# Weighing the values of four heads in one piece instead of three, behind the transposes of the row maxima

## The diff under test

The three pieces of a unit's weighing, in the middle ticks of three heads in a row (4u+4, 4u+5, 4u+6), become one piece in the middle tick of head 4u+5. The transposes of the maxima go from the last tick of head 4u-4 to the middle tick of head 4u-3, directly ahead of the weighing of the unit two before; what takes them out and sends them moves to the last tick of that head. Taking out, turning and dividing the outputs come one head earlier. The splitting of the maxima on GpSimd stays where it was. `pv_mm` counts units in place of pieces.

```diff
-        WEIGH_AT = UNIT
-        TAKE_AT = WEIGH_AT + NB - 1
-        TURN_AT = WEIGH_AT + NB
+        ROWS_AT = MAX_AT + 1
+        WEIGH_AT = UNIT + 1
+        TAKE_AT = WEIGH_AT
+        TURN_AT = WEIGH_AT + 1
         NORM_AT = TURN_AT + 1
-        AHEAD = (TURN_AT - MAX_AT) // UNIT
+        AHEAD = (TURN_AT - ROWS_AT) // UNIT
...
-                    u = starts(n, MAX_AT) if n is not None and b == NB - 1 else None
+                    u = starts(n, ROWS_AT) if n is not None and b == NB - 1 else None
...
-                        act.wait_ge(pv_mm, NB * ((k - PRING) // UNIT) + b + 1)
+                        act.wait_ge(pv_mm, (k - PRING) // UNIT + 1)
...
-                    act.wait_ge(pv_mm, NB * (u + 1))
+                    act.wait_ge(pv_mm, u + 1)
...
-                        if (u := starts(n, MAX_AT)) is not None:
+                        if (u := starts(n, ROWS_AT)) is not None:
                             max_rows(u)
...
-                def weigh(u, b):
+                def weigh(u):
...
-                    if b == 0 and u % (NH // UNIT) == 0:
+                    if u % (NH // UNIT) == 0:
                         pe.wait_ge(*took("v", a))
-                    pe.wait_ge(cut, NB * (UNIT * u + UNIT - 1) + b + 1)
-                    if b == 0 and u:
+                    pe.wait_ge(cut, NB * UNIT * (u + 1))
+                    if u:
                         pe.wait_ge(pv_sb, u)
-                    for _, kt, size, at in BANKS[b]:
-                        at += PROB_AT[b]
-                        for j in range(UNIT):
-                            ins = mm(bank(PV, T - size, T, 32 * j, 32 * j + HD + 1), vaug[a % 2][:, kt, h + j, :],
-                                     prob[:, (UNIT * u + j) % PRING, at:at + size], b == 0, b == NB - 1)
+                    for b in range(NB):
+                        for _, kt, size, at in BANKS[b]:
+                            at += PROB_AT[b]
+                            for j in range(UNIT):
+                                ins = mm(bank(PV, T - size, T, 32 * j, 32 * j + HD + 1), vaug[a % 2][:, kt, h + j, :],
+                                         prob[:, (UNIT * u + j) % PRING, at:at + size], b == 0, b == NB - 1)
                     ins.then_inc(pv_mm, 1)
...
                     if n is not None and b == 1:
-                        for part in range(NB):
-                            if (u := starts(n, WEIGH_AT + part)) is not None:
-                                weigh(u, part)
+                        if (u := starts(n, ROWS_AT)) is not None:
+                            max_rows(u)
+                        if (u := starts(n, WEIGH_AT)) is not None:
+                            weigh(u)
                     if n is not None and b == NB - 1:
-                        if (u := starts(n, MAX_AT)) is not None:
-                            max_rows(u)
                         if (u := starts(n, TURN_AT)) is not None:
                             outputs(u)
```

## What the kernel has to compute

```python
# layer 0 (layer 1 differs in its projections, biases and its blocked causal mask)
attn = jnp.einsum('bhql,bkl->bhqk', q_lat, c_kv) / sqrt(hs)
attn = jnp.where(causal[None, None], attn, -jnp.inf)
attn = jax.nn.softmax(attn, axis=-1)
y_lat = jnp.einsum('bhqk,bkl->bhql', attn, c_kv)
y = jnp.einsum('bhql,hld->bqhd', y_lat, v_eff).reshape(B, T, C)
```

## The kernel as it stood

| | |
|---|---|
| median of the runs | 1556.97 us |
| profiled execution | 1561.93 us, its span 1560.2 us |
| TensorE matmul busy | 1326.6 us (85%) |
| VectorE busy | 931.0 us (60%) |
| ScalarE busy | 711.2 us (46%) |
| GpSimd busy | 559.7 us (36%) |
| matmuls of the weighing (`ps<-prob,vaug`) | 2048 records, 182.3 us busy |
| transposes of the maxima (`ps<-ident_b,qmp`) | 256, 26.0 us busy |
| TensorE's granted clock | 0.924 of full speed |

### Its profile

One profiled execution on the slowest core, in us unless ns is written; L12 is line 12 of the kernel. 1 busy time (PEld: TensorE's weight loads), 2 busy tenths in 40 slices (PEclk: granted clock), 3 DMA queues, 4 the chain that ended last, 5 costly groups with the idle time before them and its releaser, 6 DMA issues.

```text
span 1560.2 us, 25567 instructions
## 1 busy us (share of the span) xinstructions
PE 1326.6 (85%) x8280; PEld 752.5 (48%) x8280; DVE 931.0 (60%) x3688; ACT 711.2 (46%) x1491; POOL 559.7 (36%) x1287
## 2 busy tenths in 40 slices
PE   1878488999999999889999999799998798887885
PEld 1336334654466447544574457443664365433442
DVE  6113254765577547665667556844767477786772
ACT  1222124554455445454455444554546364554553
POOL 1121113442344245343444334333544333334331
PEclk9988788999999999999999999999999999998888
DMA  7000201112020202021121102020211102022000
GB/s 222 17 25 7 73 28 46 47 31 65 14 87 12 82 9 77 20 63 34 35 66 61 34 13 87 11 82 5 64 36 45 52 21 73 19 79 74 23 16 14
DMA packets 49194, 72.97 MB, mean 47 GB/s; under 512 B 7113, under 2 KB 40796, under 8 KB 44454
## 3 DMA queue, kind: packets, MB, share of 16 engines
q1 hardware_dynamic: 41398, 61.72, 13.2%
q10 hardware_dynamic: 3568, 6.22, 1.3%
q0 software_dynamic: 4096, 3.40, 0.8%
HBM read 51.76 MB, written 24.36 MB: 49 GB/s over the span
## 4 chain that ended last, share of the span: by engine, by line
PE 63%; DVE 20%; issue 5%; DMA 3%; ACT 3%; POOL 3%; SPq 1%; POOLq 0%; DVEq 0%; ACTq 0%
PE ps L1158 58%; DVE ps L1124 7%; DVE xn L972 2%; PE ps L1170 2%; DVE stats L957 2%; DMA krep<-k_out 2%; PE ps L1359 1%; DVE dispt L1087 1%; PE ps L1348 1%; DVE mv L960 1%; DVE qmax L1124 1%; POOL sent L766 1%; DMA k_out<-kparts 1%; DVE x L1098 1%; DVE dispt L1095 1%
## 5 line engine op out<-in xcount | busy, mean ns | idle before, releaser
L1124 DVE CUSTOM_DVE_ANT_0 ps<-ps,mask 128x512 f32<-128x512 f32 (+3 forms) x1024 | 487.8, 510 | 316.9 <-PE ps L1158 313.7
L903 ACT ACTIVATE prob<-ps 128x384 f32<-128x384 f32 (+1 forms) x768 | 396.0, 525 | 385.9 <-PE ps L1158 381.8
L797 POOL TENSOR_SCALAR_AFFINE_SELECT prob<-prob 128x128 f32<-128x128 f32 (+1 forms) x768 | 268.9, 355 | 619.9 <-ACT prob L903 615.6
L1158 PE MATMUL ps<-krep,qrep 96*128 96x512 bf16 (+3 forms) x1024 | 284.4, 320 | 101.4 <-DVE qmax L1124 75.5
L1158 PE MATMUL ps<-qrep,krep 99*128 99x512 bf16 (+3 forms) x1024 | 280.2, 316 | 3.8 <-ACT prob L903 3.1
L1158 PEld LDWEIGHTS ps<-krep,qrep 96*128 96x128 bf16 x1024 | 96.1, 100 | 347.6 <-DVE qmax L1124 207.4
L1158 PE MATMUL ps<-dispt,rw_sb 128*128 128x512 f32 x480 | 215.9, 594 | 1.6 <-ACT dispt L832 1.6
L1158 PE MATMUL ps<-prob,vaug 128*9 128x512 f32 (+3 forms) x2048 | 182.3, 453 | 0.6 <-POOL prob L797 0.6
L766 POOL DMA_INDIRECT sent<-xn,to_row x128 | 127.5, 996 | 92.5 <-DVE to_row L1025 51.1
L1124 DVE DVE_READ_ACCUMULATOR2_ANT qmax<- 128x1 f32 x1024 | 144.0, 141 | 0.0
L1158 PEld LDWEIGHTS ps<-dispt,rw_sb 128*128 128x128 f32 x480 | 89.3, 190 | 96.7 <-issue 91.1
(11 more groups left out here) (163 smaller groups left out, 1499.2 us busy)
## 6 DMA issues: line engine op xcount, KB each, us to landing
qrep<-q_out SPq DMA_DIRECT2D x96, 192.0 KB
krep<-k_out SPq DMA_DIRECT2D x96, 192.0 KB
q_out<-qparts SPq DMA_DIRECT2D x16, 384.0 KB, 2.5
k_out<-kparts SPq DMA_DIRECT2D x16, 384.0 KB, 2.5
dispt<-sent SPq DMA_DIRECT2D x16, 342.5 KB, 3.2
ew_sb<-L_ffn_eW ACTq DMA_DIRECT2D x1, 2048.0 KB, 13.0
x<-L_attn_x SPq DMA_DIRECT2D x8, 256.0 KB, 4.9
sent<-xn,to_row POOLq DMA_INDIRECT x128
```

Source lines behind the costliest of these rows:

```text
L797: pool.affine_select(out=v, in_=v, compare_op=ALU.is_ge, fill=0.0, base=0, pattern=blocks_of + [[1, P]], channel_multiplier=-1).then_inc(c ...
L903: act.activation(prob[:, k % PRING, PROB_AT[b]:PROB_TO[b]], bank(B0 + score_bank(k, b), 0, width(b)), ACT.Exp).then_inc(ex, 1)
L1124: ins = dve.tensor_tensor_reduce(out=v, in0=v, in1=mask[:, T - size:T], scale=1.0, scalar=LOWEST, op0=ALU.add, op1=ALU.max, accum_out=qmax ...
L1158: return pe.matmul(o, left, right, start=start, stop=stop, skip_group_check=True)
```

## A guess before measuring

TensorE was taken to set most of the end (63% of the chain, VectorE 20%); 18 us off, plus 2 to 4 saved waiting, less 2 to 4 idling, gave about 19 off: 1538 us, 8 in 10 between 1523 and 1555.

## Timing with the edit

Slower: a run takes 3.8% more time than it did.

The kernel after takes 1618.22 us (median of 5 runs, 1611.62 to 1621.01) against 1556.97: 1.0378 times as long, 95% interval 1.0353 to 1.0403. It is slower by 61 us, where 19 us less were forecast; its profiled execution took 1611.62 us, with a span of 1609.8.

The account below looks back on a forecast made before the run.

Parts of the forecast that it names:

- That changing between full-width matmuls and the weighing costs about 0.19 us a time, 24 us in all: Around the weighing pieces: about 0.19 us of TensorE per piece, two pieces fewer for each of 64 units, 24 us.
- That three quarters of it come off the time, since the chain puts 63% on TensorE and VectorE binds only now and then: Interleaved stretch, 200 to 1500 us: some three quarters of the 24 us saved lie on the path, 18 us off.
- That the burst costs 2 to 4 us where VectorE idles in it: In the 2.3 us weighing burst, VectorE and ScalarE are fed nothing; where VectorE binds, perhaps 2 to 4 us lost.
- That the later transposes save 2 to 4 us of waiting: Maxima's transposes come two ticks later, leaving the split of maxima more time; may save 2 to 4 us of waiting.
- That TensorE's clock stays: Interleaved stretch: the prediction has no term for TensorE's clock and gives no size for it.
- That the strongest way to the other side is VectorE running dry, 1565 us: In the burst of most units, VectorE runs dry: some 0.5 us in 64 units, 1565 us; no chance of its own.

## Looking back

### Why the prediction was wrong

Some words first. A tick is the step in which query matmuls make one PSUM bank of scores for VectorE and key matmuls one for ScalarE; a head has three ticks, a unit of four heads twelve. The burst is the weighing in one piece, some 2.3 us in which no scores are made. The interleaved stretch is where heads and the router, expert and mixing steps of other batches (the side steps) share the ticks; it was 1273.5 us long before.

The main cause: the weighing was the work under which VectorE and ScalarE caught up with the scores, and in one piece it stands in one tick of twelve. Making it one piece and leaving everything else took the kernel from 1559.67 to 1606.95 us, while moving the transposes alone gave 1553.52. In the interleaved stretch the full change cost 49.9 us: TensorE stood idle 47.3 us longer, and the lower clock cost 18.4, against 15.8 saved.

**That changing between full-width matmuls and the weighing costs about 0.19 us a time, 24 us in all.** This term was about right. At full clock the weighing took 2.27 us in one piece, from its start to the next query matmul, and 0.98, 0.77 and 0.76, so 2.51, in three; and it began 0.26 us after the key matmuls of 256+128 columns, where a query matmul follows them after 0.17. By these distances two pieces fewer save 0.24 + 2 x 0.09 = 0.42 us a unit, an estimate of 27 us for 64 units. TensorE's full-clock busy time shows less, 15.8 us with the change and 16.6 with the one piece alone, because more stops leave more pipelined ends that count as busy: with the one piece alone the stretch had 257 stops of TensorE instead of 204, and at 0.16 us each (a record of 0.33 us where the next matmul starts after 0.17) the 16.6 become 25, an estimate. The Trainium skill says in TensorEngine Tiling (Array Packing), Key Properties, that a change of the tiling mode, and not of the tile alone, drains TensorE. The trace agrees, with these 0.24 us saved behind the pieces of a unit.

**That three quarters of it come off the time, since the chain puts 63% on TensorE and VectorE binds only now and then.** This is where the forecast failed: the two pieces were counted as time that goes, while VectorE had been emptying its banks under them. TensorE's 75.5 us of waiting for row maxima counted only what was left after the weighing, placed in three heads, had covered the rest; with the one piece alone they rose to 102.5. Added up over all units by tick, the idle time came where the pieces went: the two ticks that lost one and the tick behind each were idle for 98.4 us instead of 52.5, the burst's own tick and the two behind it for 9.0 instead of 20.7.

**That the burst costs 2 to 4 us where VectorE idles in it.** This is the term that was mis-sized: the idle time that came was 47.3 us, 29.7 with the one piece alone. The mechanism was looked for in the wrong place: TensorE waits in the ticks left without weighing and not around the burst. Three short pieces in consecutive or next but one ticks, with no long burst and the other steps in their new places, still took 1602.73 us against 1558.32. Which engine is waited for is secondary. With the row maxima taken from 16 columns a block in both kernels the change still cost 47.2 us (1498.67 to 1545.87), the wait for ScalarE's exponentials rising from 6.7 to 32.9 us.

**That the later transposes save 2 to 4 us of waiting.** TensorE's waits for the split maxima fell from 9.1 to 6.4 us, so this held.

**That TensorE's clock stays.** It was not in the sum. The chip granted the lower level, 1.2 GHz, for 291.9 us of the span after and 237.4 of the one before. In a unit of the kernel with the one piece alone it fell after four ticks of scores alone and a wait of 1.48 us for row maxima, and was back at 2.4 GHz when the unit ended; with the full change TensorE was never busy at the lower level in the three ticks right behind a piece. The Trainium skill, in TensorE: Matmul & The Clock Gate, Terms, puts the price of throttled time at that time multiplied by one less the granted share; by that the 54.5 us more would cost 27.3 us, an estimate. Counting only the part in which TensorE was busy, 36.8 us more in the stretch, it is the 18.4 us above; no run here separates the two.

**That the strongest way to the other side is VectorE running dry, 1565 us.** The sign was this one's, with the size far too small. VectorE did idle in the burst, 1.70 us in the unit that was looked at, but lightening VectorE did not remove the difference.

Put back one at a time, the transposes (1609.58 us), the turning of the outputs (1614.09) and the layout of the side steps (1611.01) left 51 to 54 of the 61 us. With the turning or the side steps put back, TensorE's waits for the divided outputs went from 11.8 back to 2.8 and 0.7 us, and the time did not follow.

What stays open: how much of the lower clock follows from the idle time alone, since no run changed one without the other; which of the moved steps, if any, make the 14 us between the one piece alone and the full change, whose intervals just overlap (1.0228 to 1.0364 and 1.0353 to 1.0403); and how even the spread of the weighing has to be, since only three spacings were tried, two with the loss and one without.

### What to carry to other kernels

Work of an engine that lies between the steps of a tight producer and consumer pair is not only cost: it is the time in which the consumers catch up, and a short wait in the profile may be short because of it. Before gathering such work to save on changes of mode, count for each tick what the consumers need and what the producer has left to do there, and set the saving (here 16 us of busy time) against the ticks that are left bare (47 us of idle time, 18 of clock). Not every gathering costs: with only the transposes moved directly ahead of a piece the kernel was 0.5% faster, though no run shows why.

### What the runs showed of the hardware that was not expected

- Equal busy time hid two changes of opposite sign. TensorE was busy 1326.6 us before and 1326.7 after; in the interleaved stretch that was 15.8 us less work at full clock and 18.4 us more from a lower one.
- Busy time hid waiting: the last matmul ahead of a stop has a record of 0.33 us, where the next one begins after 0.17 in a row, and the stretch had 300 stops instead of 204.
- The same group of matmuls, transposes and weighing, took 2.48 us at full clock and 4.03 where it began at the lower level.
- Lighter row maxima changed the clock of another engine: with VectorE busy 528.1 us instead of 828.5 in the stretch, TensorE's lower level was granted for 159.2 us of the span instead of 237.4. Of the 59.5 us that this took off the stretch, 34.2 came from the clock and 24.6 from idle time.
